# Reordering the last steps of a two-layer graph attention kernel, and merging its score operation, on one core

## The chip, the core and the metric

The program runs on one core of one Trainium2 chip. The metric is the device time of one execution in microseconds (us). TensorE, VectorE, ScalarE, GpSimd and SyncE are called PE, DVE, ACT, POOL and SP below, as in the profile.

## What is computed

4096 rows of 512 features and a 4096 x 4096 matrix `adj` (mostly zero, with values up to 5.42, and filled on the diagonal) go through two layers. Cut to what matters:

```python
h = relu(layernorm(x))                                  # layer 0
a = (h @ Wq + bq) @ (h @ Wk + bk).T / sqrt(512)
x = x + softmax(a + adj + adj) @ (h @ Wv + bv)

h = relu(layernorm(x))                                  # layer 1
wh = h @ weight                                         # 8 heads of 64
e = leaky_relu(awh_i[:, None] + awh_j[None]) + (1 - adj) * -1e10
x = x + einsum('ijh,jhf->ihf', softmax(e, axis=1), wh)
```

In layer 1, 1e10 outweighs everything else, so the softmax of a row puts all its weight on the column where `adj` is largest, unless the two largest are nearly equal. Row i of the result is then `x1[i] + wh[argmax_j adj[i, j]]`. The kernel works this way and has a general branch (`If(general)`) for the other case, which isn't taken with these inputs.

## The kernel before, in words

The 4096 rows are 32 tiles (NT) of 128 rows. The columns are 8 blocks (NB) of 512.

**Prologue.** It multiplies the weights, normalizes the input, and leaves in SBUF the transposed `h` (tile `ht`, 8 MB in blocks of columns, high and low half in float16) and the values `v` (8 MB, in the same way). The left operand of the scores lies in DRAM and is loaded tile by tile (`tb`).

**Main phase** (`main_phase` L226, and SP's own list of steps, L410 to L421). A step works on three tiles at once: the scores of tile t (`tq`), the attention product of tile t-1 (`ta`) and layer 1 of tile t-2 (`tl`). There are 34 steps: the last but one has no scores left, the last has only layer 1 of tile 31. Each matrix product is made of three float16 products (`split_mm` L1025), so every block is 12 matmuls of 128 x 512, whether it is a block of scores, of the attention product, or layer 1 (four chunks). These are called units here. PE's order in a step (L1091) is written out by hand: scores 0 and 1; then for g from 2 to 7 scores g and product g-2 (LAG = 2), with layer 1 behind product 2; then products 6 and 7: 17 units. Scores go to banks 0 to 3 of PSUM, and score g waits until DVE has read score g-4 (`s_done`). The product accumulates in bank 4, layer 1 in bank 6.

**DVE**, for each block of a step (L833): the low half of a block of probabilities (`p_low` L829), the largest `adj` values and their places (MAX8 L868, FIND_INDEX8 L871), score = product + row constant + adj (L873), and its maximum (TENSOR_REDUCE L876). Behind block 7 comes the shift of the softmax (L879, L881), which lets ACT begin the exponentials (L611) of the tile. ACT also writes the high half (L627); SP then turns both halves by a DMA transpose (L333) into one of four slots `pt`, from which PE takes the product. At the start of a step DVE forms `x1`, the result of layer 0 (L849), its statistics (L852, L855), POOL takes the root (`rsqrt`, L489 and L491), DVE normalizes (L885), ACT and DVE write `h1s` (L633, L889), SP turns it by a DMA transpose into `h1t` (L343), PE multiplies it by the layer 1 weights, ACT reads out `whs` (L641), and SP writes it to DRAM (L352).

**The end.** `x1` of each tile goes to DRAM (L348). When the last scores free `ht`, SP reads it back into that space (`x1_all`, `load_x1` L354): 28 tiles within the step of tile 31's scores, one load of four tiles behind each block of scores, two tiles in the next step (L384), and tile 30 at its end (L402). `wh` rows of all tiles but the last are gathered from DRAM by 32 indirect DMAs of POOL (`gather` L530, one of 128 rows each), which begin once `wh` of tile 30 has landed: 7 ahead of tile 31's `rsqrt` (SPLIT), 25 behind it. The space is `v`, freed as the last product goes through it. The last tile's `wh` isn't gathered. It stays in SBUF as `late`, in two float16 halves, and a one-hot matrix adds its rows: a DMA spreads the indices over the partitions, DVE compares (L920). DVE adds `x1` to the gathered rows (`add_x1` L939, twelve tiles ahead of `late`), PE multiplies one-hot and `late` (L1178, two matmuls for a tile, four banks in turn), DVE adds the two (L1019), and SP writes out two tiles at a time (L461).

POOL's queue in the last but one step: the maximum over all rows for the flag of `general` (`reduce_over_rows`, a partition_all_reduce, L541), then `x + bv` for tile 31 (L526), then the root for tile 30.

## Time and profile before

| | |
|---|---|
| three runs | 1688.9, 1692.9, 1697.11 us (median 1692.9) |
| the profiled execution | 1691.82 us, of which 1690.0 us lie between its first and last instruction (the span) |
| mean granted clock of PE | 0.986 of full speed |
| busy share of the span | PE 97%, DVE 71%, ACT 25%, POOL 10% |
| chain that ended last, by engine | PE 86%, DVE 7%, POOL 2%, issue 2%, DMA 2% |
| time between the last block of the attention product and the end of the span | about 61 us |

Times in the rows are counted from the start of the span. A timeline row has the start, the duration, the engine and line, the operation and its tiles, how many instructions follow each other, and in brackets how long the engine had been idle and what ended that. SPq is the time SP spends issuing a DMA. The duration of a matmul in a row is its own latency: 12 of them show 2.75 us but begin every 2.59 us when they follow on one another.

### The profile page before, as it was taken

To read this page: it belongs to the slowest core of one execution; us is meant where nothing else is said; L and a number is where in the kernel's file an instruction comes from. 1 tells how busy PE (TensorE), PEld (TensorE's weight loads), DVE (VectorE), ACT (ScalarE), POOL (GpSimd) and SP (SyncE) were. 2 spreads that over 40 slices of the span, in tenths; PEclk is the share of its full clock that TensorE was granted. 3 is DMA by queue.
4 is the path that set the end of the run, shared out by engine and by line. 5 is a ranking of instruction groups with operands and counts; after the bars stand their busy time and mean duration, and the time that the engine had idled before them with its cause. 6 is when DMAs were issued, how large, how long until landed. Compare 5 with 4: busy or idle time off the path is not lost.

```text
span 1690.0 us, 24283 instructions
## 1 busy us (share of the span) xinstructions
PE 1632.6 (97%) x7433; PEld 732.6 (43%) x7433; DVE 1203.9 (71%) x2507; ACT 424.9 (25%) x942; POOL 170.8 (10%) x189
## 2 busy tenths in 40 slices
PE   7899999999999999999999999999999999999865
PEld 3344444444444444444444444444444444444321
DVE  6888597767777777777777777777777767776537
ACT  3133222222222222222222222222222222222110
POOL 2333300000000000000000000000000000000043
PEclk9999999999999999999999999999999999999977
DMA  7455355555555555555555555555555555554878
GB/s 238 123 161 131 124 150 124 122 119 122 125 126 122 119 123 127 122 130 130 130 130 130 125 123 124 128 120 125 130 130 122 123 119 121 122 127 111 249 187 306
DMA packets 416275, 233.27 MB, mean 138 GB/s; under 512 B 345968, under 2 KB 345968, under 8 KB 416112
## 3 DMA queue, kind: packets, MB, share of 16 engines
q1 hardware_dynamic: 413680, 224.47, 54.8%
q0 software_dynamic: 2560, 8.39, 1.6%
q8 instruction: 15, 0.25, 0.1%
q14 instruction: 20, 0.16, 0.0%
HBM read 115.35 MB, written 33.56 MB: 88 GB/s over the span
## 4 chain that ended last, share of the span: by engine, by line
PE 86%; DVE 7%; POOL 2%; issue 2%; DMA 2%; ACT 0%; SPq 0%; DVEq 0%; POOLq 0%; ACTq 0%
PE bank L1030 86%; POOL v L535 2%; DVE h1t L712 1%; DVE stats L689 1%; DVE rows L700 1%; DVE rows L705 1%; DMA v<-in_L_gnn_Wk_dram 0%; DVE ci L871 0%; DVE cm L868 0%; DVE rows L873 0%; DMA v<-wh_scratch,idx_all 0%; DMA h1t<-h1s 0%; POOL rstd L491 0%; DMA work<-gmat 0%; DVE wijf L762 0%
## 5 line engine op out<-in xcount | busy, mean ns | idle before, releaser
L1030 PE MATMUL bank<-v,work 128*128 128x512 f16 x3072 | 698.3, 381 | 7.0 <-DMA work<-gmat 6.1
L1030 PE MATMUL bank<-ht,tb 128*128 128x512 f16 x3072 | 693.4, 379 | 0.0
L1030 PEld LDWEIGHTS bank<-v,work 128*128 128x128 f16 x3072 | 301.2, 98 | 373.2 <-DMA work<-gmat 8.9
L1030 PEld LDWEIGHTS bank<-ht,tb 128*128 128x128 f16 x3072 | 300.6, 98 | 362.5
L873 DVE SCALAR_TENSOR_TENSOR rows<-bank,r_all,rows 128x512 f32<-128x512 f32 x256 | 189.0, 738 | 204.0 <-PE bank L1030 204.0
L611 ACT ACTIVATE rows<-rows,shift 128x512 f32<-128x512 f32 x256 | 181.5, 709 | 415.2 <-DVE shift L881 415.2
L829 DVE SCALAR_TENSOR_TENSOR gmat<-rows,gmat 128x512 f16<-128x512 f32 x256 | 174.2, 681 | 11.8 <-ACT gmat L627 11.8
L876 DVE TENSOR_REDUCE bmax<-rows 128x1 f32<-128x512 f32 x256 | 175.6, 686 | 8.9
L868 DVE MAX8 cm<-rows 128x8 f32<-128x512 f32 x256 | 175.6, 686 | 0.2 <-DVE r_all L824 0.2
L871 DVE FIND_INDEX8 ci<-cm,rows 128x8 uint32<-128x512 f32 x256 | 175.2, 684 | 0.0
L627 ACT ACTIVATE gmat<-rows 128x512 f16<-128x512 f32 x256 | 154.7, 616 | 11.9 <-DMA work<-gmat 8.7
L641 ACT ACTIVATE whs<-bank 128x512 f32<-128x512 f32 x32 | 19.1, 597 | 393.6 <-PE bank L1030 393.6
L849 DVE SCALAR_TENSOR_TENSOR x<-bank,rinv,xt 128x512 f32<-128x512 f32 x32 | 24.0, 751 | 118.9 <-PE bank L1030 118.9
L1030 PE MATMUL bank<-w1p,h1t 128*128 128x512 f16 x384 | 91.0, 388 | 15.6 <-DMA h1t<-h1s 15.6
L489 POOL TENSOR_SCALAR rstd<-mv 128x1 f32<-128x1 f32 (+1 forms) x40 | 16.9, 422 | 793.4 <-DVE mv L855 745.3
L526 POOL TENSOR_TENSOR xt<-xt,bvb 128x512 f32<-128x512 f32 x32 | 42.2, 1320 | 530.6 <-DMA xt<-in_x_dram 523.3
L1030 PE MATMUL bank<-work,ht 128*128 128x512 f16 x384 | 86.6, 384 | 8.7 <-DVE v L717 5.6
L1030 PE MATMUL bank<-ht,gmat 128*128 (+1 forms) x384 | 84.2, 379 | 0.0
L633 ACT ACTIVATE h1s<-xt 128x512 f16<-128x512 f32 x32 | 20.2, 630 | 247.7 <-DVE xt L885 247.7
L1030 PEld LDWEIGHTS bank<-w1p,h1t 128*128 128x128 f16 x384 | 38.1, 100 | 63.5 <-DMA h1t<-h1s 16.6
L1030 PEld LDWEIGHTS bank<-work,ht 128*128 (+1 forms) x384 | 37.4, 99 | 57.4 <-issue 12.7
L1030 PEld LDWEIGHTS bank<-ht,gmat 128*128 128x128 f16 x384 | 37.5, 98 | 45.3
(92 smaller groups left out, 674.6 us busy)
## 6 DMA issues: line engine op xcount, KB each, us to landing
rows<-in_adj_dram SPq DMA_DIRECT2D x256, 256.0 KB, 3.1
rows<-in_x_dram SPq DMA_DIRECT2D x8, 1024.0 KB, 6.4
tt_scratch<-rows SPq DMA_DIRECT2D x8, 1024.0 KB, 5.2
tb<-tt_scratch SPq DMA_DIRECT2D x32, 256.0 KB, 2.7
xt<-in_x_dram SPq DMA_DIRECT2D x32, 256.0 KB, 3.1
out_dram<-x SPq DMA_DIRECT2D x32, 256.0 KB, 3.3
out_dram<-v SPq DMA_DIRECT2D x16, 512.0 KB, 4.1
wh_scratch<-whs SPq DMA_DIRECT2D x31, 256.0 KB, 3.4
```

Of the source, the lines that this page charges most:

```text
L526: nc.gpsimd.tensor_tensor(xt[:, ta.par], xt[:, ta.par], bvb[:, :], ALU.add).then_inc(xb_ok, 1)
L535: pool.indirect_dma_start(out=gath[:, t], out_offset=None, in_=wh_dram[:, :], in_offset=bass.IndirectOffsetOnAxis(idx_all[:, t:t + 1], 0))\
L611: nc.scalar.activation(rows[:, ta.par, g * BW:(g + 1) * BW], rows[:, ta.par, g * BW:(g + 1) * BW], ACT.Exp, scale=2.0, bias=shift[:, ta.pa ...
L627: nc.scalar.activation(split[:, g % SLOTS, 0], rows[:, ta.par, g * BW:(g + 1) * BW], ACT.Copy, scale=P_UP)\
L633: nc.scalar.activation(h1s[:, 0], xt[:, tl.par], ACT.Relu).then_inc(h1_hi, 1)
L829: nc.vector.scalar_tensor_tensor(split[:, g % SLOTS, 1], rows[:, ta.par, g * BW:(g + 1) * BW], P_UP, split[:, g % SLOTS, 0], ALU.mult, ALU ...
L849: nc.vector.scalar_tensor_tensor(x1[:, :], av_ps[:, :], rinv[:, 0:1], xt[:, tl.par], ALU.mult, ALU.add).then_inc(x1_ok, 1)
L868: link(nc.vector.max(cm[:, g], s))
L871: nc.vector.max_index(ci[:, g], cm[:, g], s)
L873: nc.vector.scalar_tensor_tensor(s, qk_ps[g % 4][:, :], r_all[:, ds(tq.t, 1)], s, ALU.add, ALU.add).then_inc(s_done, 1)
L876: link(nc.vector.reduce_max(bmax[:, g:g + 1], s, AX.X))
L1030: ins = nc.tensor.matmul(dst, a, b, start=first and n == 0 and m == 0, stop=last and n == len(cs) - 1 and m == 2)
```

## The change

Eight things are changed:

1. The score operation L873 and the maximum L876 become one instruction, `tensor_tensor_reduce`, in all 256 blocks. The row constant is left out there and put into the shift, at the cost of one more small operation for each tile.
2. In the step of tile 31's scores, products lie four blocks behind (LAST_LAG) and not two: scores 0 to 4, product 0, layer 1, score 5, product 1, score 6, product 2, score 7, products 3 to 7. The last product goes to bank 5 and not to bank 4.
3. `x1` is read back in loads of two tiles, eight of them from block 4 on in that step, seven in the next. Tile 30 is copied on the chip by ACT.
4. For tiles 30 and 31, PE turns the normalized rows (`turn`, four float32 transposes into bank 7), and ACT and DVE write `h1t` from PSUM, where `h1s` and a DMA transpose were.
5. In the last but one step, DVE writes the low halves of blocks 0 to 4 and the indices ahead of `x1` of tile 30 (before: blocks 0 and 1); PE puts layer 1 of tile 30 behind product 2 of tile 31. ACT does its part of layer 1 behind all eight blocks.
6. `partition_all_reduce` moves behind tile 30's root on POOL. Eight gathers, not seven, lie ahead of tile 31's root. The semaphores of the last gathers count pairs of tiles.
7. The final sum: PE opens a bank with a product that no one reads, DVE writes gathered row + `x1` over it, the one-hot products accumulate onto that, ACT copies the sum out. Five banks in turn, not four.
8. The last two tiles are written out one at a time.

The diff, cut to its core:

```diff
-PRE = 12
+LAST_LAG = 4
+SPLIT = 8
+SEEDS = 5
 SLOTS = 4
 EPS = 1e-5
...
+        def av_of(t):
+            return bank[5] if isinstance(t, int) and t == NT - 1 else bank[4]
+        def turned(tl):
+            return isinstance(tl.t, int) and tl.t >= NT - 2
+        def gathered(t):
+            return (gath_in[t // Q], 16 * Q) if t < 24 else (gath_in[6 + (t - 24) // 2], 32)
+        def read_back(t):
+            return x1_in[t // Q], 32 if t // Q < NG - 1 else 16
...
+                    if load_back and g >= LAST_LAG:
+                        sp.wait_ge(qk_done, NB * tq.t + g)
+                        for n in range(2 * (g - LAST_LAG), 2 * (g - LAST_LAG) + 2):
+                            load_x1(n)
...
+                sp.wait_ge(qk_done, NB * NT)
                 for g in range(NB):
                     if g == NB - 1:
                         send_wh(tl)
                     transpose(ta, g)
-                    if g == 0:
-                        sp.wait_ge(qk_done, NB * NT)
-                        sp.wait_ge(x1_out, 16 * (NT - 2))
-                        load_x1(NG - 1, Q - 2)
-                    if g == 1:
-                        send_x1(tl)
-                    if g == 3:
-                        transpose_h1(tl)
-                    if g == 4:
+                    if g < NB - 1:
+                        if g == NB - 2:
+                            sp.wait_ge(x1_out, 16 * (NT - 2))
+                        load_x1(2 * LAST_LAG + g)
+                    if g == 2:
                         sp.wait_ge(idx16_ok, 1)
                         sp.dma_start(idx_dram, idx16[:, :]).then_inc(idx16_out, 16)
-                sp.wait_ge(x1_out, 16 * (NT - 1))
-                sp.dma_start(x1_all[:, NT - 2], out_rows[NT - 2]).then_inc(x1_in[NG - 1], 16)
-                sp.wait_ge(idx16_out, 16)
-                sp.dma_start(idx_row, idx_dram.rearrange("t p -> (t p)").partition_broadcast(P)).then_inc(idx_row_in, 16)
+                    if g == 3:
+                        send_x1(tl)
+                        sp.wait_ge(p_lo, NB * (NT - 1))
+                        sp.wait_ge(idx16_out, 16)
+                        sp.dma_start(idx_row, idx_dram.rearrange("t p -> (t p)").partition_broadcast(P))\
+                            .then_inc(idx_row_in, 16)
...
             def first_gathers():
+                reduce_over_rows()
...
+            def turn_high(tl):
+                act.wait_ge(turn_mm, tl.t - (NT - 2) + 1)
+                act.wait_ge(wh_mm, tl.t)
+                nc.scalar.activation(tile_of(h1t[:, 0]), turn_ps[:, :], ACT.Relu).then_inc(h1_hi, 1)
...
+                if tl is not None and turned(tl):
+                    if tl.t == NT - 2:
+                        act.wait_ge(x1_ok, NT - 1)
+                        act.wait_ge(qk_done, NB * NT)
+                        nc.scalar.activation(x1_all[:, NT - 2], x1[:, :], ACT.Copy).then_inc(x1_kept, 1)
+                    turn_high(tl)
+                    wh_evict(tl)
...
+            with act.Else():
+                for t in range(NT):
+                    act.wait_ge(fix_mm, t + 1)
+                    nc.scalar.activation(gath[:, t], fix_ps[t % SEEDS][:, :], ACT.Copy).then_inc(sum_ok, 1)
...
+            def seed(t):
+                dve.wait_ge(*gathered(t))
+                if t < NT - 2:
+                    dve.wait_ge(*read_back(t))
+                dve.wait_ge(opened, t + 1)
+                row = x1[:, :] if t == NT - 1 else x1_all[:, t]
+                nc.vector.tensor_tensor(fix_ps[t % SEEDS][:, :], gath[:, t], row, ALU.add).then_inc(seed_ok, 1)
             def step(tq, ta, tl):
-                ahead = 2 if tq is None and ta is not None else 0
+                last = tq is None
+                ahead = 5 if last and ta is not None else 0
                 for g in range(ahead):
                     p_low(ta, g)
+                if last and ta is not None:
+                    idx_out()
...
+                    if ta is None:
+                        for t in range(3):
+                            seed(t)
...
-                        nc.vector.scalar_tensor_tensor(s, qk_ps[g % 4][:, :], r_all[:, ds(tq.t, 1)], s,
-                                                       ALU.add, ALU.add).then_inc(s_done, 1)
-                        dve.wait_ge(s_done, NB * tq.t + g + 1)
-                        link(nc.vector.reduce_max(bmax[:, g:g + 1], s, AX.X))
+                        alone()
+                        nc.vector.tensor_tensor_reduce(s, qk_ps[g % 4][:, :], s, 1.0, LOWEST, ALU.add, ALU.max,
+                                                       bmax[:, g:g + 1]).then_inc(s_done, 1)
                         if g == NB - 1:
-                            settle()
+                            r = r_all[:, ds(tq.t, 1)]
+                            dve.wait_ge(s_done, NB * (tq.t + 1))
                             link(nc.vector.reduce_max(rmax[:, :], bmax[:, :], AX.X))
                             settle()
-                            nc.vector.tensor_scalar(shift[:, tq.par:tq.par + 1], rmax[:, :], -2.0, None,
-                                                    op0=ALU.mult).then_inc(shift_ok, 1)
+                            link(nc.vector.tensor_scalar(rmax[:, :], rmax[:, :], r, None, op0=ALU.add))
+                            settle()
+                            nc.vector.tensor_scalar(shift[:, tq.par:tq.par + 1], r, rmax[:, :], 2.0,
+                                                    op0=ALU.subtract, op1=ALU.mult).then_inc(shift_ok, 1)
...
+                if tl is not None and turned(tl):
+                    if ta is None:
+                        for t in range(3, SEEDS):
+                            seed(t)
+                    dve.wait_ge(h1_hi, tl.t + 1)
+                    nc.vector.scalar_tensor_tensor(tile_of(h1t[:, 1]), turn_ps[:, :], 0.0, tile_of(h1t[:, 0]),
+                                                   ALU.max, ALU.subtract).then_inc(h1_lo, 1)
...
             with dve.Else():
-                for t in range(NT):
-                    if PRE + t < NT:
-                        add_x1(PRE + t)
-                    dve.wait_ge(fix_mm, t + 1)
-                    dve.wait_ge(pre_ok, t + 1)
-                    nc.vector.scalar_tensor_tensor(gath[:, t], fix_ps[t % 4][:, :], 1.0 / LATE_UP, gath[:, t],
-                                                   ALU.mult, ALU.add).then_inc(sum_ok, 1)
+                dve.wait_ge(x1_kept, 1)
+                for t in range(SEEDS, NT):
...
+            def turn(tl):
+                pe.wait_ge(h1_ok, tl.t + 1)
+                for c in range(C):
+                    ins = nc.tensor.transpose(turn_ps[:, c * P:(c + 1) * P], xt[:, tl.par, c * P:(c + 1) * P], ident[:, :])
+                ins.then_inc(turn_mm, 1)
+            def open_bank(t):
+                pe.wait_ge(x1_ok, NT - 1)
+                pe.wait_ge(s_done, NB * NT)
+                if t >= SEEDS:
+                    pe.wait_ge(sum_ok, t - SEEDS + 1)
+                nc.tensor.matmul(fix_ps[t % SEEDS][:, :], w1p[:, 0, 0, 0:P], w1p[:, 0, 0], start=True, stop=False)                    .then_inc(opened, 1)
...
+                        if lag == LAST_LAG and g == NB - 1:
+                            pe.wait_ge(wh_ok, NT - 2)
+                            transpose_argmax()
...
+            step(Tile(0, NT - 1), Tile(0, NT - 2), Tile(0, NT - 3), lag=LAST_LAG)
+            ta, tl = Tile(0, NT - 1), Tile(0, NT - 2)
+            for g in range(NB):
+                product(ta, g)
+                if g == 1:
+                    turn(tl)
+                if g == 2:
+                    pe.wait_ge(idx16_ok, 1)
+                    layer1(tl)
+            for t in range(SEEDS):
+                open_bank(t)
+            turn(ta)
+            layer1(ta)
...
                 for t in range(NT):
-                    if t >= 4:
-                        pe.wait_ge(sum_ok, t - 3)
+                    pe.wait_ge(seed_ok, t + 1)
                     for a in range(2):
-                        ins = nc.tensor.matmul(fix_ps[t % 4][:, :], one_hot[:, t * P:(t + 1) * P], late[:, a],
-                                               start=a == 0, stop=a == 1)
+                        ins = nc.tensor.matmul(fix_ps[t % SEEDS][:, :], one_hot[:, t * P:(t + 1) * P], late[:, a],
+                                               start=False, stop=a == 1)
                     ins.then_inc(fix_mm, 1)
+                    if t >= 1 and t - 1 + SEEDS < NT:
+                        open_bank(t - 1 + SEEDS)
...
```

## Rows read from the trace of the kernel before

**Rows 1.** Page, slices of the span: PE's granted clock in tenths
```profile
PEclk9999999999999999999999999999999999999977
```

**Rows 2.** Windows, a steady step: us, busy us of PE, PEld, DVE, ACT, POOL
```profile
288.00:332.00 44.00, 44.00 (x205) 19.94 (x204) 31.23 (x68) 11.24 (x26) 2.50 (x3) 1.00 0.56 121
```

**Rows 3.** Timeline: the first two steps of the main phase
```profile
207.39 28.65 PE L1030 MATMUL bank<-ht,tb 128*128 128x512 f16 x132
...
227.48 0.73 DVE L873 SCALAR_TENSOR_TENSOR rows<-bank,r_all,rows 128x512 f32<-128x512 f32 x1
...
230.35 0.73 DVE L873 SCALAR_TENSOR_TENSOR rows<-bank,r_all,rows 128x512 f32<-128x512 f32 x1
...
232.23 0.72 ACT L611 ACTIVATE rows<-rows,shift 128x512 f32<-128x512 f32 x1 [23.22 <-DVE shift L881]
...
238.20 4.42 PE L1030 MATMUL bank<-v,work 128*128 128x512 f16 x12 [2.15 <-DMA work<-gmat]
```

**Rows 4.** Page, costliest groups: the score operation and the maximum behind it
```profile
L873 DVE SCALAR_TENSOR_TENSOR rows<-bank,r_all,rows 128x512 f32<-128x512 f32 x256 | 189.0, 738 | 204.0 <-PE bank L1030 204.0
...
L876 DVE TENSOR_REDUCE bmax<-rows 128x1 f32<-128x512 f32 x256 | 175.6, 686 | 8.9
```

**Rows 5.** What touches h1t (ns min/median/max); it is scratch in the prologue
```profile
L712 DVE SCALAR_TENSOR_TENSOR h1t<-rows,whs x32: 677/692/4874, 22.2 to 175.3; 128x512 f32<-128x512 f32 x32
L712 DVE DVE_READ_ACCUMULATOR h1t<-rows,whs x32: 75/77/83, 22.8 to 175.9; 128x1 f32 x16, - x16
...
DMA to landing us min/median/max: 3.3/3.6/7.1
```

**Rows 6.** Timeline: the step of tile 31's scores and the product behind it
```profile
1563.38 0.68 DVE L889 SCALAR_TENSOR_TENSOR h1s<-xt,h1s 128x512 f16<-128x512 f32 x1
...
1566.88 2.76 SPq L343 DMA_TRANSPOSE h1t<-h1s  x1
...
1574.00 2.76 PE L1030 MATMUL bank<-w1p,h1t 128*128 128x512 f16 x12 [2.72 <-DMA h1t<-h1s]
...
1598.49 2.75 PE L1030 MATMUL bank<-v,work 128*128 128x512 f16 x12 [0.90 <-DVE x L849]
...
1601.55 2.76 PE L1030 MATMUL bank<-v,work 128*128 128x512 f16 x12 [0.31 <-DMA work<-gmat]
...
1607.97 5.30 PE L1030 MATMUL bank<-v,work 128*128 128x512 f16 x12 [3.66 <-DMA work<-gmat]
```

**Rows 7.** Timeline and chain: from tile 30's layer 1 to the last gather
```profile
1597.32 0.27 PE L1132 MATMUL bank<-ident,idxf_all 128*32 128x128 f32 x1
...
1601.32 1.25 POOL L526 TENSOR_TENSOR xt<-xt,bvb 128x512 f32<-128x512 f32 x1 [7.31 <-issue]
...
1620.16 1.49 SPq L352 DMA_DIRECT2D wh_scratch<-whs  x1
...
1624.74 1.30 POOL L535 DMA_INDIRECT v<-wh_scratch,idx_all  x1 [21.24 <-PE bank L1030]
...
1629.06 1.28 DVE L920 TENSOR_SCALAR rows<-rows,pcol 128x4096 f16<-128x4096 f16 x1 [9.09 <-DMA rows<-idx_scratch]
...
1630.83 0.75 DVE L849 SCALAR_TENSOR_TENSOR x<-bank,rinv,xt 128x512 f32<-128x512 f32 x1
...
1637.35 1.24 SPq L343 DMA_TRANSPOSE h1t<-h1s  x1
...
1641.97 5.30 PE L1030 MATMUL bank<-w1p,h1t 128*128 128x512 f16 x12 [12.87 <-DMA h1t<-h1s]
...
1649.25 1.90 PE L1178 MATMUL bank<-h1s,rows 128*128 128x512 f16 x8 [1.98 <-DVE h1s L952]
...
1666.22 7.07 DMA v<-wh_scratch,idx_all
```

**Rows 8.** Windows, the last stage; last columns: granted clock, DMA share, GB/s
```profile
1649.20:1690.00 40.80, 24.01 (x64) 5.12 (x64) 31.53 (x52) 0.00 (x0) 13.70 (x15) 0.73 0.87 309
1680.00:1684.00 4.00, 4.00 (x15) 1.48 (x13) 3.90 (x7) 0.00 (x0) 0.00 (x0) 0.75 1.02 376
```

165 lines of the change are left out of this document (90 added, 75 removed).

## The prediction

> **What bounds the kernel now.** I read the slices of the page first: the granted clock stays at its top until the last two of 40 slices [rows 1], so whatever isn't ideal lies at the end. Then a steady step by windows: in 44 us PE is busy for 44.00 and DVE for 31.23 [rows 2]. PE sets the pace there, and no DVE operation that gets shorter can shorten it. A timeline of the start of the main phase shows one hole: PE idles 2.15 us before the first product, and those 12 matmuls take 4.42 us where 12 take 2.75 at the full clock [rows 3, 6]. A timeline of the end shows the rest: PE waits 2.72 us for `h1t` of tile 29, then 0.90, 0.31 and 3.66 us at three blocks of the last product, and the block behind the last hole runs at half clock (5.30 us) [rows 6]. Behind the last product, the chain of waits follows POOL's gathers, the last one's landing (7.07 us) and DVE's sums [rows 7]. In that last stage the DMA engines are 0.87 busy over 40.8 us, and 1.02 when only results are written [rows 8].
>
> **The change, part by part.** Everything is reckoned against the profiled execution (1691.8 us, span 1690.0); the median of the runs is 1.1 us above it, and I put the sum on the median.
>
> *The merged score operation.* 256 times it replaces L873 (738 ns) and L876 (686 ns) [rows 4]. The trace has no such operation. The nearest is an operation that also accumulates: 692 ns and 77 ns for reading the accumulator [rows 5]. I take 0.75 + 0.08 us. The lowest bound is 0.68 in all, the highest twice L873 plus 0.08, 1.55 us. In steady steps the gain is nothing: PE is the cover, with 12.8 us to spare in a step, so nothing would be lost there either unless the operation took about 3.0 us (0.74 + 0.69 + 12.8/8, less 0.1).
>
> *The first step.* It has scores only, and DVE is slower than PE: L873 comes every 2.87 us (227.48 to 230.35), a unit of PE every 2.59 (11 of them in 28.65) [rows 3]. A block costs DVE 0.61 us less, 2.27, so PE leads. Eight units end at 207.39 + 20.7 = 228.1; DVE's last merged operation starts some 0.2 later, and with the maximum over blocks, the added small operation (0.2) and the shift, the exponentials begin at 229.8, not 232.23. The first turned block lands 2.4 us earlier, and PE, which had waited 2.15, needn't wait. Then the clock needn't fall: 4.42 - 2.75 = 1.67. Together -3.8.
>
> *The step of tile 31's scores.* Layer 1 of tile 29 comes two products (5.2 us) earlier on PE, at 1571.28 - 5.18 = 1566.1. Its input comes earlier too: three maxima fewer ahead of L889 (3 x 0.61), and no read-back between it and the DMA transpose, since the loads now begin with block 4. L889 then starts at 1561.55. The low half, block 3's transpose (1.24 to issue) and the rest of SP's queue put the issue at 1564.35. Landing takes 3.6 (median) to 7.1 (this very one, behind loads) [rows 5, 6]. That is 1568.0 to 1571.5, a stall of 1.9 to 5.4 us against 2.72. I take 1.9, as loads no longer lie ahead: -0.9, bound +2.6.
>
> *The cover of the last product.* From the last score to the first turned block of tile 31 the chain shift, exponential, halves and DMA takes 8.9 us: three units (7.8) and most of the 0.90 wait. Five units, 13.0 us, now cover it, and bank 5 takes away the wait for L849. The 3.66 us hole has another cause: blocks 2 and on stood behind `x1` and the root on DVE, and the root stood behind the partition_all_reduce on POOL, which shows as 7.31 us of "issue" ahead of L526 [rows 7]. Five low halves ahead of `x1` fill all four slots. The holes go, 4.87 us, and the slow block, 5.30 - 2.75 = 2.55: -7.4. The reduce costs nothing behind the root: the flag isn't needed for 25 us, and the gathers not for 13. Four float32 transposes are added; the one in the trace took 0.27 [rows 7]: +1.1. Layer 1 of tile 30 costs PE the same. Its work on ACT stands behind the eighth high half, which needs the turned block 3; if this lands at 7.1 instead of 3.6, PE would wait 1 us.
>
> *`x1` of tile 31.* L849 stood behind the one-hot comparison, which began 1.77 us before it as the product ended [rows 7]. The indices now leave two blocks earlier and it is over by then: -1.5. With the above, `x1` of tile 31 moves by -0.9 - 7.4 + 1.1 - 1.5 = -8.7, from 1630.83 to 1622.1.
>
> *From there to the first one-hot product.* Before: 18.4 us (1630.83 to 1649.25). The DMA transpose goes, 1637.35 to 1641.97, 4.6 us. Four transposes come, 1.1 at full and 2.2 at half clock, of which I take 1.5, and five seeds (some 0.69 each, as L876) beside the root and the turn, of which the last must wait for eight gathers to land: 0.3. Layer 1 stays at the 5.30 us of a half clock, since PE still idles ahead of it. Net -2.8: the first one-hot product begins 11.5 us earlier, at 1637.7.
>
> *The gathers.* `wh` of tile 30 left SP at 1620.16 and the first gather began 4.6 later [rows 7]. Product 7 of tile 30 ended at 1597.6 (1598.49 less the idle 0.90 [rows 6]) and now ends 0.9 earlier. Two units, the turn and two more units make 11.5 us, read-out and issue 0.9, landing 4.6: gathers begin at 1613.6, 11.1 earlier, and the last is issued at 1655.1. The seven read-backs now stand between SP's transposes, 0.6 us of issue each; a transpose is issued four units (10.4 us) before its use, which covers 7.1 of landing.
>
> *The last stage.* A tile cost DVE two operations; now one DVE, one ACT and three matmuls work side by side in five banks, some 0.75 us a tile, so 24 us for 32. That isn't the bound. The DMA engines are: 0.87 x 40.8 = 35.5 us of work at full share (12.6 MB), and the change takes none of it away, for the gathers lead the first one-hot product by 24.1 us as they did before (24.5). I add 2.5 us, in which the first results aren't there yet or only the last transfer runs: 38.0, against 40.8: -2.8. The floor is 35.5, the ceiling 40.8, or more if PE binds (below).
>
> Sum: -3.8 - 11.5 - 2.8 = -18.1; 1692.9 - 18.1 = 1674.8.
>
> **Rivals.** *The merged operation runs at half rate*, 1.55 us. A block of the first step then costs DVE 3.0 us. The exponentials begin 1.2 later than now, so the hole grows to 3.4 us and the clock falls as before: +1.2 for -3.8. L889 isn't earlier in step 31, 1.6 more of stall. Together 6.6 worse: 1681.4. For it: the operation does the work of two in one pass, and none like it is in the trace. Against: accumulating cost only 77 ns [rows 5]. The Trainium skill (Vector Engine (DVE) Microarchitecture Reference, "Points that are easy to get wrong") says that an operation of this family with two sources in SBUF that aren't bf16 runs at half throughput, for want of a port to read the accumulator. By that rule L712, which has just that, should take some 1.4 us; its median is 692 ns, so the trace disagrees, and here one source is in PSUM. Chance 0.13.
>
> *PE binds the last stage.* A tile now needs three matmuls, not two. At half clock one takes 0.43 us (5.30 for 12 less the last one's own latency), so 32 tiles take 41 us, some 44 with start and end. The clock there was 0.73 on the mean [rows 8]. It happens if the clock stays down after the layer 1 product. 6 us worse: 1681. Against: before, the first one-hot products ran at full clock (8 in 1.90 us [rows 7]). Chance 0.10.
>
> *Faster yet*: no stall in step 31 (-1.9), layer 1 of tile 31 at full clock (-2.5), DMA at its floor (-2.5): 1668. Chance 0.15.
>
> *Read-backs jam the last product*: transposes landing over 10 us after issue, both for the slots and for `wh`, with either rival above: about 1687, within 0.5%. Chance 0.06.
>
> *Slower*: DVE becomes the bound of every step. The point is 3.0 us for a merged operation. Beyond it, each 0.1 us costs 8 x 0.1 us in each of 31 steps, 25 us. At 3.2 us, it is 50 - 5: 1738. For it: an operation unknown to the trace. Against: it would have to be four times as slow as anything else on 512 columns. Chance 0.04.
>
> **How the numbers follow.** The forecast has 0.52. A measurement can tell about 0.5% from no change, so faster means below 1684.4: 0.52 + 0.13 + 0.10 + 0.15 = 0.90; same 0.06; slower 0.04. The range takes in the stall's bound (+2.6), the floor and the ceiling of the last stage, and the half-rate and PE rivals: 1667 to 1683.
>
> **What would show it.** L873's successor at 0.75 us and PE with no hole at 236 us; a PE wait of about 2 us before layer 1 of tile 29; none over 1 us in the last product; first gather near 1610 (with the head's 3.8 off), first one-hot product near 1634, last gather near 1651, end near 1672; DMA share above 0.9 in the last stage. The forecast is wrong if DVE's idle time in steady steps has gone, if PE waits for `work` in the last product, or if DMA idles in the last stage while PE or ACT is busy throughout.

## The result and the profile after

The changed kernel takes 1681.68 us (median of 5 executions, 1680.08 to 1682.87) against 1692.9; the ratio is 0.9936, with a 95% interval of 0.9916 to 0.9956. It is faster by 11.2 us, where 18.1 were forecast: inside the range, and 6.9 us short. The profiled execution took 1681.68 us, its span 1679.8.

Two groups of the page first; the columns after the count are total us, mean ns of one, and idle time ahead of them.

```profile
L936 DVE CUSTOM_DVE_ANT_0 rows<-bank,rows 128x512 f32<-128x512 f32 x256 | 174.6, 682 | 346.1 <-PE bank L1088 346.0
...
L874 DVE SCALAR_TENSOR_TENSOR gmat<-rows,gmat 128x512 f16<-128x512 f32 x256 | 195.6, 764 | 4.2 <-ACT gmat L667 4.2
```

The merged operation costs 682 ns, and another 83 for reading its accumulator. Together that is 0.77 us, where the two operations that it replaces took 1.42 [rows 4]. In a steady step DVE is now busy for 26.39 us, where it was 31.23 [rows 2], and PE is busy for all 44.00 as before, so that nothing is gained there:

```profile
288.00:332.00 44.00, 44.00 (x206) 19.94 (x204) 26.39 (x68) 11.23 (x26) 2.30 (x3) 1.00 0.58 124
```

The low halves (L874) show a mean of 764 ns; why, these runs don't tell, and PE covers it.

The timeline of the same kernel, in the order of time, from the start of the main phase to the first one-hot product:

```profile
207.81 28.65 PE L1088 MATMUL bank<-ht,tb 128*128 128x512 f16 x132
236.29 2.75 PE L1088 MATMUL bank<-v,work 128*128 128x512 f16 x12
...
1563.65 2.76 PE L1088 MATMUL bank<-w1p,h1t 128*128 128x512 f16 x12 [1.11 <-DMA h1t<-h1s]
...
1597.44 0.60 PE L1162 MATMUL bank<-ident,xt 128*128 128x128 f32 x4
...
1599.25 4.16 SPq L351 DMA_TRANSPOSE work<-gmat  x1
...
1603.06 13.11 PE L1088 MATMUL bank<-v,work 128*128 128x512 f16 x60
1603.26 0.60 ACT L653 ACTIVATE whs<-bank 128x512 f32<-128x512 f32 x1 [4.53 <-PE bank L1088]
1604.21 3.04 SPq L351 DMA_TRANSPOSE work<-gmat  x1
...
1605.32 0.39 POOL L562 PARTITION_ALL_REDUCE redall<-red  x1 [9.91 <-issue]
...
1607.92 0.47 SPq L370 DMA_DIRECT2D wh_scratch<-whs  x1
...
1613.41 1.30 POOL L556 DMA_INDIRECT v<-wh_scratch,idx_all  x1 [7.70 <-issue]
...
1616.27 0.75 DVE L912 SCALAR_TENSOR_TENSOR x<-bank,rinv,xt 128x512 f32<-128x512 f32 x1 [8.15 <-PE bank L1088]
...
1617.91 0.18 DVE L918 BATCH_NORM_AGGREGATE mv<-stats 128x2 f32<-128x6 f32 x1 [0.16 <-DVE stats L915]
...
1622.51 0.94 POOL L556 DMA_INDIRECT v<-wh_scratch,idx_all  x1 [0.30 <-issue]
1630.68 0.25 POOL L510 TENSOR_SCALAR rstd<-mv 128x1 f32<-128x1 f32 x1 [7.23 <-issue]
...
1632.25 1.12 PE L1162 MATMUL bank<-ident,xt 128*128 128x128 f32 x4 [15.00 <-DVE xt L950]
...
1634.78 5.30 PE L1088 MATMUL bank<-w1p,h1t 128*128 128x512 f16 x12 [1.42 <-DVE h1t L961]
...
1642.06 1.04 PE L1281 MATMUL bank<-h1s,rows 128*128 128x512 f16 x4 [1.97 <-DVE h1s L1014]
```

The reader is to see three things. The hole at the head and the slow block behind it are gone [rows 3], and so are the holes of the last product [rows 6]: the block at 236.29 and the 60 products from 1603.06 have no idle time ahead of them, and 12 products take 2.75 us or less. SP takes 4.16 and 3.04 us over two transposes, so that `wh` of tile 30, ready on ACT at 1603.86, leaves at 1607.92. And the root of tile 31 (L510) begins at 1630.68, though its statistics were ready at 1618.09 and POOL's eighth gather was over at 1623.45: 7.23 us of "issue", in which POOL waits for nothing that the profile shows. PE meanwhile idles for 15.00 us.

Windows of the last stage:

```profile
1641.00:1679.80 38.80, 25.98 (x91) 7.66 (x91) 18.95 (x28) 19.20 (x33) 19.38 (x17) 0.80 0.94 343
1656.00:1664.00 8.00, 7.36 (x32) 2.30 (x32) 6.82 (x11) 5.97 (x10) 6.41 (x5) 1.00 1.04 411
```

From the first one-hot product to the end it takes 37.7 us against 40.8 [rows 8], with the DMA engines 0.94 busy, and full in its middle.

The prologue, which no experiment touches, doesn't always take as long. In the traces the first score product of the main phase begins at 204.5 us (e5, e11, e12), at 205.3 (e7), or between 207.4 and 208.7 (all others). Single times show the same two groups: the four of e11 are 1666.25, 1666.69, 1670.04 and 1670.78 us. Medians of a few executions carry that. So the traces below are also compared from the first score product of the main phase (207.39 in the trace of before, 207.81 after) on. In the two rows here, a product of the prologue waits 1.74 us in the trace of the changed kernel

```profile
39.06 5.34 PE L1088 MATMUL bank<-work,ht 128*128 128x512 f16 x24 [1.74 <-DVE gmat L794]
```

and 0.29 in that of e5 below, where it starts 3.35 us earlier:

```profile
35.71 5.34 PE L1088 MATMUL bank<-work,ht 128*128 128x512 f16 x24 [0.29 <-DVE gmat L794]
```

All the kernels in one table. Each ratio is to runs of the kernel before on the same chip (medians of 1690.6 to 1692.9 us). The middle columns are us from the first score product to `x1` of tile 31, to the first one-hot product and to the end of the span; the last is from the one-hot product to the end. Each stands on one trace of its kernel. How far such a number repeats shows where kernels share code: `x1` comes at 1408.4 to 1408.9 in ten of them (after, e1, e2, e5, e6 and e8 to e12), but the first one-hot product at 1427.6 in e10 and 1425.6 in e12, which have the same code until then. A difference of 1 or 2 us in the last three columns is weak evidence.

| kernel | median us | ratio to before | x1(31) | one-hot | end | last stage |
|---|---|---|---|---|---|---|
| before | 1692.9 | | 1423.4 | 1441.9 | 1482.6 | 40.8 |
| after | 1681.68 | 0.9936 [0.9916, 0.9956] | 1408.5 | 1434.3 | 1472.0 | 37.7 |
| e1 reduce back | 1674.65 | 0.9903 [0.9888, 0.9919] | 1408.4 | 1425.5 | 1463.8 | 38.3 |
| e2 tick | 1674.59 | 0.9896 [0.988, 0.9912] | 1408.8 | 1427.1 | 1465.6 | 38.4 |
| e3 two operations | 1688.55 | 0.9978 [0.9966, 0.9989] | 1416.1 | 1440.6 | 1479.1 | 38.5 |
| e4 merge only | 1685.5 | 0.9966 [0.9955, 0.9977] | 1416.5 | 1434.0 | 1475.3 | 41.3 |
| e5 late loads | 1667.14 | 0.9863 [0.9845, 0.988] | 1408.4 | 1422.0 | 1460.4 | 38.5 |
| e6 split 4 | 1672.66 | 0.9889 [0.9873, 0.9904] | 1408.4 | 1420.7 | 1461.8 | 41.2 |
| e7 lag 2 | 1684.1 | 0.9958 [0.9944, 0.9971] | 1413.0 | 1438.5 | 1476.3 | 37.8 |
| e8 half the writes | 1676.1 | 0.9904 [0.9888, 0.992] | 1408.8 | 1434.7 | 1468.2 | 33.5 |
| e9 late loads, split 4 | 1671.59 | 0.9875 [0.9856, 0.9894] | 1408.4 | 1420.5 | 1461.5 | 41.0 |
| e10 narrow seeds | 1673.95 | 0.9894 [0.9877, 0.991] | 1408.9 | 1427.6 | 1464.8 | 37.2 |
| e11 all loads late | 1668.36 | 0.9867 [0.9847, 0.9887] | 1408.4 | 1422.3 | 1459.9 | 37.6 |
| e12 narrow, half | 1668.53 | 0.987 [0.9848, 0.9893] | 1408.4 | 1425.6 | 1457.6 | 32.0 |

In this measure the forecast was 1482.6 - 18.1 = 1464.5, and the changed kernel ends 7.5 us later.

### The profile page after: what moved, and what is told of

Read it like the earlier page. It is cut to its first block, busy times and chain, and to the rows that moved or that the text cites. A ratio compares the mean times of both kernels' runs of the same rounds, so it can differ in the third digit from the quotient of the medians.

```text
span 1679.8 us, 24688 instructions
## 1 busy us (share of the span) xinstructions
PE 1631.6 (97%) x7473; PEld 735.8 (44%) x7473; DVE 1029.7 (61%) x2507; ACT 444.7 (26%) x975; POOL 171.9 (10%) x189
## 4 chain that ended last, share of the span: by engine, by line
PE 88%; DVE 5%; POOL 2%; issue 2%; DMA 1%; SPq 1%; ACT 0%; POOLq 0%; DVEq 0%; ACTq 0%
PE bank L1088 87%; POOL v L556 2%; DVE h1t L757 1%; DVE stats L734 1%; DVE rows L745 1%; DVE rows L750 1%; SPq L351 1%; DMA v<-in_L_gnn_Wk_dram 1%; DMA v<-wh_scratch,idx_all 0%; POOL rstd L512 0%; DVE wijf L807 0%; DMA wh_scratch<-whs 0%; DVE v L762 0%; DMA h1t<-h1s 0%; DVE h1t L843 0%
## 5 line engine op out<-in xcount | busy, mean ns | idle before, releaser
L936 DVE CUSTOM_DVE_ANT_0 rows<-bank,rows 128x512 f32<-128x512 f32 x256 | 174.6, 682 | 346.1 <-PE bank L1088 346.0
L874 DVE SCALAR_TENSOR_TENSOR gmat<-rows,gmat 128x512 f16<-128x512 f32 x256 | 195.6, 764 | 4.2 <-ACT gmat L667 4.2
L510 POOL TENSOR_SCALAR rstd<-mv 128x1 f32<-128x1 f32 (+1 forms) x40 | 16.8, 419 | 893.9 <-DVE mv L918 838.2
L547 POOL TENSOR_TENSOR xt<-xt,bvb 128x512 f32<-128x512 f32 x32 | 41.3, 1291 | 470.5 <-DMA xt<-in_x_dram 470.5
L640 ACT ACTIVATE h1s<-xt 128x512 f16<-128x512 f32 x30 | 18.9, 630 | 205.3 <-DVE xt L950 205.3
L1088 PEld LDWEIGHTS bank<-work,ht 128*128 (+1 forms) x384 | 37.3, 99 | 57.5 <-issue 12.5
L1088 PEld LDWEIGHTS bank<-ht,gmat 128*128 128x128 f16 x384 | 37.6, 98 | 45.3
L633 ACT ACTIVATION_READ_ACCUMULATOR rows<-rows,shift 128x1 f32 x256 | 47.9, 187 | 0.0
```

The lines of the kernel that those rows point to most:

```text
L547: nc.gpsimd.tensor_tensor(xt[:, ta.par], xt[:, ta.par], bvb[:, :], ALU.add).then_inc(xb_ok, 1)
L633: nc.scalar.activation(rows[:, ta.par, g * BW:(g + 1) * BW], rows[:, ta.par, g * BW:(g + 1) * BW], ACT.Exp, scale=2.0, bias=shift[:, ta.pa ...
L640: nc.scalar.activation(h1s[:, 0], xt[:, tl.par], ACT.Relu).then_inc(h1_hi, 1)
L874: nc.vector.scalar_tensor_tensor(split[:, g % SLOTS, 1], rows[:, ta.par, g * BW:(g + 1) * BW], P_UP, split[:, g % SLOTS, 0], ALU.mult, ALU ...
L936: nc.vector.tensor_tensor_reduce(s, qk_ps[g % 4][:, :], s, 1.0, LOWEST, ALU.add, ALU.max, bmax[:, g:g + 1]).then_inc(s_done, 1)
L1088: ins = nc.tensor.matmul(dst, a, b, start=first and n == 0 and m == 0, stop=last and n == len(cs) - 1 and m == 2)
```

## The experiments

The first theory, A: the reduce and what it brings, which the forecast put at nothing behind the root, costs the missing 7 us.

**e1, the reduce ahead of the last-but-one step again.**

```diff
 def first_gathers():
-    reduce_over_rows()
...
-main_phase(pool, step, (step_n,), (2,), between=first_gathers)
+main_phase(pool, step, (step_n,), (2,), before=reduce_over_rows, between=first_gathers)
```

> The changed kernel with one thing undone: POOL's partition_all_reduce stands ahead of the last but one step again, as before the change. Theory A (POOL reloads code: an instruction without tiles stands ahead of the reduce and another ahead of the first tensor operation behind it, and the second one cost the 7.2 us of idle ahead of tile 31's root at 1630.68): the reload now falls between the reduce (about 1583) and tile 30's root (1594.5), where POOL is idle; tile 31's root follows the eighth gather at once, the first one-hot product comes 6 to 7 us earlier than 1642.1, and the span is 5 to 7 us shorter than 1679.8. Theory B (POOL waits for its own gathers, or DVE's seeds hold it off): the idle time ahead of tile 31's root stays at 7 us, and the span stays.

1674.65 us; POOL's timeline, with the first one-hot product:

```profile
1583.49 0.39 POOL L562 PARTITION_ALL_REDUCE redall<-red  x1 [32.58 <-DVE red L987]
1590.99 1.26 POOL L547 TENSOR_TENSOR xt<-xt,bvb 128x512 f32<-128x512 f32 x1 [7.11 <-issue]
...
1623.06 0.45 POOL L510 TENSOR_SCALAR rstd<-mv 128x1 f32<-128x1 f32 x1
...
1633.87 1.45 PE L1280 MATMUL bank<-h1s,rows 128*128 128x512 f16 x4 [1.97 <-DVE h1s L1013]
```

The 7.11 us are still there. They now lie ahead of an operation that nobody waits for, and the root of tile 31 follows the eighth gather without idle time: A holds. The one-hot product comes 8.8 us earlier from the first score product and the end 8.2, somewhat more than the 6 to 7 and 5 to 7 expected: the first gather comes 1.0 us earlier as well.

**e2, one tiny POOL operation behind the reduce**, everything else as in the change.

```diff
     nc.gpsimd.partition_all_reduce(redall[:, :], red[:, :], P, RMAX).then_inc(redall_ok, 1)
+    nc.gpsimd.tensor_scalar(tick[:, :], mhalf[:, 0:1], 1.0, None, op0=ALU.mult)
```

> The changed kernel with one small operation of one column added on POOL right behind the partition_all_reduce. Theory A (reload): the 7 us move from tile 31's root to this operation, which lies in the 7.7 us in which POOL waits for wh of tile 30 to land; the span is 5 to 7 us shorter than 1679.8, and the first gather is at most 1 us later. Theory B (gathers or seeds hold POOL off): the added operation costs under 1 us and the 7 us ahead of tile 31's root stay.

1674.59 us; POOL's timeline:

```profile
1605.30 0.38 POOL L563 PARTITION_ALL_REDUCE redall<-red  x1 [9.77 <-issue]
1612.70 0.26 POOL L564 TENSOR_SCALAR tick<-mhalf 128x1 f32<-128x1 f32 x1 [7.02 <-issue]
1613.97 1.30 POOL L557 DMA_INDIRECT v<-wh_scratch,idx_all  x1 [1.00 <-PE bank L1090]
```

So the price isn't the reduce's place in itself. The first built-in tensor operation behind the reduce pays 7.0 us, and the gathers in between don't: they went ahead of it in the changed kernel. Put where POOL idles anyway, the tiny operation pays it for the root. An operation was added and the kernel is 7 us faster.

The records of POOL also show what begins the 7 us: two instructions MODIFY_POOL_CONFIG of under 0.1 us each. They stand at 1623.52 and 1623.56 in the changed kernel, ahead of the root and behind the eighth gather, at 1605.64 and 1605.68 in e2, ahead of the tiny operation, and at 1583.84 and 1583.88 in e1, ahead of L547. Each time, the first tensor operation begins 7.1 to 7.2 us later.

The Trainium skill (GPSIMD Engine Reference, section 2.1 Instruction dispatch) says that the first call of a freshly loaded POOL kernel pays a load of code of about 6 us, with no instruction in the profile. The trace agrees with the kind, at 7.0 to 7.2 us; that the way back from the reduce to the built-in operations pays as well is this case's finding.

**e3, the score operation split again.** This and e4 take the change's first part away from the rest, and the rest away from it.

```diff
-nc.vector.tensor_tensor_reduce(s, qk_ps[g % 4][:, :], s, 1.0, LOWEST, ALU.add, ALU.max, bmax[:, g:g + 1])
+nc.vector.tensor_tensor(s, qk_ps[g % 4][:, :], s, ALU.add)
+nc.vector.reduce_max(bmax[:, g:g + 1], s, AX.X)
...
```

> The changed kernel with the merged score operation split into two again (sum, then maximum), nothing else. Theory A (the merge pays only where DVE leads): the hole of 2.2 us ahead of the first product and the half clock behind it come back, 3.8 us, and the stall ahead of layer 1 of tile 29 grows from 1.1 to about 2.9; the span is 4 to 7 us longer than 1679.8; steady steps stay at 44.03 us. Theory B (the merge is worth nothing): within 1 us of it.

1688.55 us. PE's timeline:

```profile
238.32 4.45 PE L1088 MATMUL bank<-v,work 128*128 128x512 f16 x12 [1.98 <-DMA work<-gmat]
...
1569.49 4.45 PE L1088 MATMUL bank<-w1p,h1t 128*128 128x512 f16 x12 [3.15 <-DMA h1t<-h1s]
```

The hole at the head is back, with its slow block, and `h1t` of tile 29 comes 3.15 us late, and this block too takes 4.45 us where 12 take 2.75; in a window around it (1568 to 1575) the granted clock is 0.76. Together the end comes 7.1 us later, as A has it.

**e4, the kernel before with the merged operation alone.**

```diff
-nc.vector.scalar_tensor_tensor(s, qk_ps[g % 4][:, :], r_all[:, ds(tq.t, 1)], s, ALU.add, ALU.add)
-nc.vector.reduce_max(bmax[:, g:g + 1], s, AX.X)
+nc.vector.tensor_tensor_reduce(s, qk_ps[g % 4][:, :], s, 1.0, -3.0e38, ALU.add, ALU.max, bmax[:, g:g + 1])
...
```

> The kernel before with the merged score operation alone. Theory A: -3.8 us from the first product, and some 1.5 to 2.7 us from a shorter stall ahead of layer 1 of tile 29, which was 2.72: -4 to -6.5 us against 1690.0. Theory B (the merge is worth nothing): within 1 us of 1690.0.

1685.5 us. PE's timeline:

```profile
1603.04 2.76 PE L1032 MATMUL bank<-v,work 128*128 128x512 f16 x12 [3.17 <-DMA work<-gmat]
...
1635.58 4.50 PE L1032 MATMUL bank<-w1p,h1t 128*128 128x512 f16 x12 [13.21 <-DMA h1t<-h1s]
...
1642.05 3.15 PE L1180 MATMUL bank<-h1s,rows 128*128 128x512 f16 x8 [1.97 <-DVE h1s L954]
```

The merged operation alone gives 7.3 us, measured from the first score product, or 6.7 of the span, a little more than the 6.5 that A allowed. The holes of the last product stay, but the block behind the longest now takes 2.76 us and not 5.30 [rows 6]: this slow block goes by the merge alone already, at a hole of 3.17 us in place of 3.66. The reordering alone (e3 against before) gives 3.5 us, and the two parts add up to 10.8, where both together gave 10.6. Its first one-hot product comes as early as the changed kernel's (1434.0 and 1434.3): the reordering moved `x1` by 8.0 us, and the root that waited on POOL took that away again (25.8 us from `x1` to the one-hot product, against 17.5 here). What was left of it is the last stage, 3.6 us shorter, and an end 3.3 us earlier.

**e5, e1 with the last four read-backs behind the eighth transpose.** Now the second miss: SP's queue ahead of `wh`.

```diff
-if g < NB - 1:
-    if g == NB - 2:
-        sp.wait_ge(x1_out, 16 * (NT - 2))
+if g < 3:
     load_x1(2 * LAST_LAG + g)
...
+sp.wait_ge(x1_out, 16 * (NT - 2))
+for g in range(3, NB - 1):
+    load_x1(2 * LAST_LAG + g)
```

> The changed kernel with the reduce back ahead of the step (as e1_reduce_back, span 1672.2) and the last four read-backs of x1 moved behind the eighth transpose of the last product. Theory A (the read-backs fill SP's queue: transposes there took 3 us to issue instead of 1.25, and wh of tile 30, ready near 1604, was sent only at 1607.1): wh is sent at most 0.5 us after it is ready, the first gather comes 2 to 3 us earlier than 1612.95, and the span is 1 to 3 us shorter. Theory B (the transposes are slow to issue by themselves, or by the load of the indices): issue times stay near 3 us and the span stays within 1 us.

1667.14 us, the fastest so far. The timeline:

```profile
1600.46 0.34 SPq L370 DMA_DIRECT2D wh_scratch<-whs  x1
...
1603.66 1.29 POOL L557 DMA_INDIRECT v<-wh_scratch,idx_all  x1 [11.59 <-issue]
...
1626.45 1.04 PE L1281 MATMUL bank<-h1s,rows 128*128 128x512 f16 x4 [1.97 <-DVE h1s L1014]
```

`wh` leaves SP as soon as it is ready, and the first gather begins 3.2 us behind its issue, not 5.5 as in the changed kernel. From the first score product, the first gather comes 5.4 us earlier than in e1 (1399.2 against 1404.6) and the end 3.4 us. Of the 5.4, SP's earlier issue of `wh` is 2.7; the rest is that the first gather follows that issue after 3.2 us, and after 5.8 in e1. The other 4 of the 7.5 us between the medians are the prologue's: these two traces differ there by 3.9. What SP spends on the three transposes ahead of `wh` (times in ns, min/median/max) falls from 7.37 us in e1, the first line, to 5.76 here, the second:

```profile
L351 SPq DMA_TRANSPOSE work<-gmat x3: 1392/2917/3064, 1596.6 to 1603.4; - x3
L351 SPq DMA_TRANSPOSE work<-gmat x3: 1232/1247/3279, 1593.0 to 1597.9; - x3
```

**e6, e1 with tile 31's root behind four gathers, and the seeds behind the operands of layer 1.**

```diff
-SPLIT = 8
+SPLIT = 4
...
-if ta is None:
-    for t in range(3):
-        seed(t)
...
+if ta is None:
+    for t in range(4):
+        seed(t)
...
```

> As e1_reduce_back, with four gathers and not eight ahead of tile 31's root, and DVE's five seeds moved behind the layer 1 operands of tile 31 (the fifth behind the low half of late). Theory A (the way to the first one-hot product bounds the start of the last stage, and POOL's queue of gathers is on it): tile 31's root starts near 1618.5 and not at 1623.1, the first one-hot product 4 to 5 us earlier than 1633.9, the span 2 to 5 us shorter than 1672.2. Theory B (the gathers and the DMA engines bound the end whatever that product does): the first one-hot product is earlier and the span within 1 us of 1672.2.

1672.66 us. The list of waits of the last stage (total us, times, longest):

```profile
DVE bank L888 <- DMA v<-wh_scratch,idx_all: 11.2, 5, 5.2
...
PE bank L1279 <- DVE bank L888: 6.4, 3, 3.6
```

The first one-hot product comes 4.8 us earlier than in e1, the end 2.0. The rest comes back as waits for gathered rows: 11.2 us on DVE. The last gather is issued at the same time as in e1 (1447.9 and 1447.6 from the first score product). Starting the last stage earlier than the data was worth less than half of itself here.

**e7, the products two blocks behind the scores again.**

```diff
...
-step(Tile(0, NT - 1), Tile(0, NT - 2), Tile(0, NT - 3), lag=LAST_LAG)
+step(Tile(0, NT - 1), Tile(0, NT - 2), Tile(0, NT - 3))
```

> The changed kernel with the products again two blocks behind the scores in the step of tile 31, the rest as changed (bank 5, five low halves ahead). Theory A (four blocks of cover are what closes the holes of the last product): layer 1 of tile 29 has no stall (-1.1), the first block of the last product waits 1 to 3 us for its transpose and later blocks wait too, 3 to 6 us in all; the span is 2 to 5 us longer than 1679.8. Theory B (bank 5 and the low halves ahead did it): no hole over 1 us, the span within 1 us of 1679.8.

1684.1 us. PE's timeline:

```profile
1600.32 2.75 PE L1088 MATMUL bank<-w1p,h1t 128*128 128x512 f16 x12 [1.95 <-issue]
...
1607.69 10.53 PE L1088 MATMUL bank<-v,work 128*128 128x512 f16 x48 [2.03 <-DMA work<-gmat]
```

The stall for `h1t` of tile 29 is gone, and the last product has four waits for turned blocks, 3.0 us in all, and 1.95 us of issue. Its first block has none, where A expected 1 to 3 us. `x1` of tile 31 comes 4.5 us later. So two more scores ahead are worth 4.5 us net of their stall.

**e8, the final result of every second pair of tiles isn't written.** That part of the result is left out: 3.67 MB of writes.

```diff
-for n in range(NT // 2 - 1):
+for n in range(0, NT // 2 - 1, 2):
     sp.wait_ge(sum_ok, 2 * (n + 1))
...
```

> The changed kernel, in which the final result of every second pair of tiles (all but the last pair) isn't written: 3.67 MB fewer in the last stage, everything else as it was. Theory A (the DMA engines bound the last stage): their share falls, gathers are issued every 1.25 us again and not every 1.58, the last one before 1661, and the span is 7 to 9.5 us shorter than 1679.8. Theory B (POOL's gathers go in step with DVE's seeds, and their pace bounds it): gathers stay at 1.58 us, the last one near 1664, and only its landing gets shorter, 2 to 5 us. Theory C (banks and ACT bound it): within 1 us.

1676.1 us. POOL's timeline of it, in which the gathers still come 1.58 to 1.59 us apart:

```profile
1655.87 1.28 POOL L556 DMA_INDIRECT v<-wh_scratch,idx_all  x1 [0.30 <-issue]
1657.46 1.28 POOL L556 DMA_INDIRECT v<-wh_scratch,idx_all  x1 [0.30 <-issue]
```

and a window with the DMA share at 0.93:

```profile
1664.00:1672.00 8.00, 5.88 (x23) 1.51 (x21) 3.78 (x7) 5.28 (x9) 3.47 (x3) 1.00 0.93 321
```

The last stage shrinks by 4.2 us, from 37.7 to 33.5; 3.67 MB at the 411 GB/s of the full window would be 8.9. I took this for theory B, that the gathers set the pace. e10 and e12 were to settle it.

**e9, e5 and e6 together.**

> The kernel with the reduce back ahead of the last-but-one step and the last four read-backs late (1667.1 us), and in it the early root: tile 31's root on POOL behind four gathers instead of eight, and the seeds behind the operands of layer 1. Theory A (x1 to the first one-hot product is what counts): the first one-hot product comes some 4 us earlier, and so does the end: 1663. Theory B (the last gather sets the end, and the gathers already run back to back): the end moves by less than 1.5 us, 1666 to 1668, while PE waits longer for seeds.

1671.59 us; its trace has the late prologue. From the first score product it ends at 1461.5, e5 at 1460.4: B's side, with the first one-hot product 1.5 us earlier. A's 4 us are not there. POOL's timeline tells why the early root doesn't help: in POOL's queue it waits 5.72 us for the statistics of `x1` and holds up the fifth gather. The last gather then comes 2.7 us later than in e5.

```profile
1619.09 0.23 POOL L511 TENSOR_SCALAR rstd<-mv 128x1 f32<-128x1 f32 x1 [5.72 <-DVE mv L918]
```

**e10, e1 with seeds of 64 columns.** 448 of 512 columns of the gathered row and of `x1` are left out of the result.

```diff
-nc.vector.tensor_tensor(fix_ps[t % SEEDS][:, :], gath[:, t], row, ALU.add)
+nc.vector.tensor_tensor(fix_ps[t % SEEDS][:, 0:64], gath[:, t, 0:64], row[:, 0:64], ALU.add)
```

> The kernel with the reduce back (1674.7 us), with each seed adding 64 columns instead of 512; the other 448 columns of the gathered row and of x1 are left out of the result. PE, ACT and the transfers have the same work. Theory B (the gathers' 1.58 us comes from POOL being held up by the seeds' two-operand adds on DVE): the gathers return to 1.25 us all the way through, the last one is issued some 4 to 6 us earlier than 1656.0, and the end comes 4 to 6 us earlier: 1669 to 1671. Theory C (the gathers are slow because the DMA engines are full): they stay at about 1.58 us and the end moves by less than 1.5 us.

1673.95 us. POOL's timeline:

```profile
1651.58 0.95 POOL L556 DMA_INDIRECT v<-wh_scratch,idx_all  x1 [0.30 <-issue]
1652.83 0.95 POOL L556 DMA_INDIRECT v<-wh_scratch,idx_all  x1 [0.30 <-issue]
```

and a window of it:

```profile
1656.00:1664.00 8.00, 6.11 (x24) 1.70 (x22) 1.10 (x6) 5.63 (x10) 0.00 (x0) 1.00 1.04 409
```

Half of theory B is shown and half falls. The gathers are back at 1.25 us to the end, with the DMA engines just as full: in this kernel it is the wide adds on DVE that stretch them to 1.58, not the transfers. From the first score product, the last gather is issued 1.3 us earlier than in e1 although the first came 1.6 later. Yet the stage is only 1.1 us shorter, and the end is 1.0 us later than in e1, not 4 to 6 earlier. That the full DMA engines take over there is the likely reason; e12 bears on it. The Trainium skill (GPSIMD Engine Reference, section 1 Specifications) has POOL's interfaces to SBUF shared with VectorE, with contention when a VectorE instruction has two SBUF inputs. A seed has two, and the trace agrees as far as the seeds of 512 columns do hold up the gathers here.

Two SBUF inputs and 512 columns alone don't do it, though. In e6, six such adds back to back leave the gathers at 0.95 us each, 1.25 apart:

```profile
1654.10 3.82 DVE L888 TENSOR_TENSOR bank<-v,ht 128x512 f32<-128x512 f32 x6 [3.04 <-DMA v<-wh_scratch,idx_all]
...
1655.34 0.94 POOL L556 DMA_INDIRECT v<-wh_scratch,idx_all  x1 [0.30 <-issue]
```

and so do the adds of the kernel before, which have the same two inputs, write to SBUF and take turns with a sum from PSUM:

```profile
1655.98 0.95 POOL L535 DMA_INDIRECT v<-wh_scratch,idx_all  x1 [0.30 <-issue]
1656.13 0.68 DVE L945 TENSOR_TENSOR v<-v,ht 128x512 f32<-128x512 f32 x1
```

In the gathers looked at one by one, those that stayed short beside such adds in e6 began within 0.01 us of an add (1654.09, 1655.34, 1656.59), and the long ones of e1 and of the changed kernel (1643.35, 1644.91; 1654.50, 1656.09) began in the middle of one, as did one of 1.26 us in e6 (1648.77). Whether that decides it, no run tests.

**e11, e1 with all seven read-backs behind the eighth transpose.**

> The kernel with the reduce back, with all seven read-backs of the last product behind its eighth transpose (with the last four: 1667.1 us). Theory D (each read-back issued between transposes holds up SP and the landing of the transposes): the three transposes that still took 2.0 us to issue come down to 1.3, no PE wait in the last product, and the time is 1664 to 1666. Theory E (the last four were all that stood in the way of wh): the same 1666 to 1668, or worse if the read-backs now delay the gathers' landings: first one-hot product with a wait for a seed that waits for read-back data, up to 1670.

1668.36 us, 1459.9 from the first score product, against e5's 1460.4. The same three transposes take 5.73 us to issue, as much as in e5 (5.76):

```profile
L351 SPq DMA_TRANSPOSE work<-gmat x3: 1246/2186/2295, 1591.7 to 1597.3; - x3
```

Theory D falls, and E stands: the three read-backs that e5 had left between the transposes aren't what slows them. What does stays open. A rival that no run tests is the load that spreads the indices (`rows<-idx_scratch`). SP issues it at 1591.06 here, at 1592.50 in e5 and at 1596.31 in the changed kernel, and all the slow transposes of the last product (2.2 us and more) begin within 8 us behind it. In the kernel before, it comes behind all of them (1623.79), and none takes over 1.29 us.

**e12, e10 and e8 together, on e1.** Both parts of the result are left out.

> The kernel with the reduce back (1674.7 us), with both cuts together: the seeds add 64 of 512 columns, and the final result of every second pair of tiles isn't written (3.67 MB fewer); both parts are left out of the result. The last stage took 38.3 us there, 37.2 with narrow seeds alone, 33.5 with fewer writes alone. Theory F (two bounds lie close together: first the DMA engines at 410 GB/s, and behind them the gathers, which the adds on DVE stretch from 1.25 to 1.58 us): now neither holds, the gathers come every 1.25 us to the end, and the stage takes 29 to 31 us, the end comes at 1665 to 1668. Theory G (only the transfers count, and the pace of the gathers never does): the stage stays at 33 to 34 us, 1669 to 1671.

1668.53 us, the median of three executions from 1663.95 to 1669.1. A fourth took 4477.85 us and is left out; the trace is of another execution and doesn't explain it. A window:

```profile
1648.00:1656.00 8.00, 7.71 (x32) 2.24 (x30) 2.10 (x9) 6.04 (x11) 2.25 (x3) 1.00 0.99 357
```

The stage takes 32.0 us, between F's 29 to 31 and G's 33 to 34. Against e10's 37.2, from which it differs by the writes alone, these are worth 5.2 us. Against e8's 33.5 the gathers' pace would be worth 1.5 us, but e8 has the reduce in another place, so this is a rough figure. Transfers come first. Beyond them PE looks like the next bound, busy for 7.71 of these 8 us, and for 8.00 of 8 us in e1 (1648 to 1656); no run takes work off it.

## Why the prediction was right, and short

**The sign, the range and most steps held.** In us from the first score product:

- Steady steps: no gain forecast, none measured.
- The head: -3.8 forecast, -4.0 measured (the first 12 products of `work` end 31.23 us behind the start, not 35.23).
- The merged operation: 0.75 + 0.08 taken, 0.68 + 0.08 measured. The half-rate rival is out, the DVE-bound rival too. The rule of the Trainium skill that was weighed there (Vector Engine (DVE) Microarchitecture Reference, "Points that are easy to get wrong") speaks of two sources in SBUF; with one in PSUM, as here, this case shows the full rate.
- The stall in step 31: 1.9 forecast, 1.11 measured. e7 shows what the two blocks pay back. The forecast put the saving at 0.9 where its own 2.72 less 1.9 makes 0.8.
- The last product: no hole, as forecast; the turn costs 0.4 us of PE's time (1597.44 to 1597.88), not 1.1. The 0.27 us that the forecast took four times is the latency of one matmul, and four in a row follow each other faster. The slow block, 2.55 of the 7.4 us put down to the cover, goes by the merge alone (e4). `x1` of tile 31 moved by 15.0 us, forecast 12.5 (8.7 and the head's 3.8). The stall's 0.8 and the turn's 0.7 are 1.5 of the 2.5. Layer 1 of tile 30, which the forecast let cost the same, took 0.3 us more before (1613.07 to 1615.99, 2.92 us for a unit of 2.59), and the head gave 0.2 more; the rest isn't taken apart.
- The last stage: -2.8 forecast, -3.0 measured (-2.5 in e1). That the transfers bound it is borne out: e8 and e12 show that fewer writes shorten it by 4.2 and 5.2 us; e6, e9 and e10 that an earlier start or shorter seeds do little for the end. The pace and the start of the gathers count too. In the seven kernels with the same last stage (after, e1, e2, e3, e5, e7, e11), the end comes 15.5 to 16.3 us behind the issue of the last gather. The PE rival priced a clock that stays down, with 41 us for 32 tiles. The granted clock is 0.50 from 1645 to 1651 but 1.00 from 1651 to 1664, so it didn't come about.

**The step that failed** is the one sentence "The reduce costs nothing behind the root: the flag isn't needed for 25 us, and the gathers not for 13." It asked who waits for the reduce's result. Nobody on the path does: DVE's operations for the flag wait for it, and are done 8 us before `x1` of tile 31. It should have asked who pays for the 7.31 us that stand in [rows 7] ahead of L526, and which operation that would be in the new order: the next built-in operation of POOL, the root of tile 31, on the path. The step from `x1` of tile 31 to the first one-hot product was to shrink by 2.8 us and grew by 7.4, from 18.4 to 25.8. With the reduce back (e1) it is 17.1, 1.5 more than forecast, since the root stands behind eight gathers (to 1623 us, its statistics ready at 1618.6), for which the forecast had no term; `x1`, 2.5 us ahead of its forecast, makes up for that. So the one-hot product is at 1425.5 (forecast 1441.9 - 15.3 = 1426.6) and the end at 1463.8 (forecast 1464.5). e1 and e2, by two routes, show that this one term is what was missing.

**What was luck.** That 1681.7 lies inside the range 1667 to 1683 is luck. The range reached so far up for the stall, the last stage, and the half-rate and PE rivals (1681.4 and 1681), and none of these came; the 7.2 us that did come had no place in it. And that e1 ends within 0.7 us of the forecast rests on misses that cancel: `x1` was 2.5 us better, the way from there to the one-hot product 1.5 us worse, and the last gather, forecast at 1443.9 from the first score product, was issued at 1447.6 (1456.2 in the changed kernel), while the end followed it after 16.2 us and not after 20.6.

**The second miss** is smaller, and cost nothing by itself: gathers were to begin 14.9 us earlier (11.1 and the head's 3.8) and began 11.8 earlier, since `wh` stood 4.1 us in SP's queue. The prediction gave each read-back 0.6 us of issue and each transpose 1.24; two transposes took 4.16 and 3.04. What makes them slow stays open (e11). e5 shows what it hides: 3.4 us, once the wait on POOL is out of the way.

The medians say much the same as the traces: without the wait on POOL the same kernel takes 1674.65 us (e1) or 1674.59 (e2), 16.6 and 16.7 less than the kernel before in the same rounds (1691.25), where 18.1 were forecast. That the first two agree so well with the 1674.8 of the forecast is in part due to its higher starting point, 1692.9.

## What to carry to other kernels

When a special operation of POOL is moved, ask which ordinary operation comes next on POOL: here it paid some 7 us each time, and a one-column operation put there in idle time paid it instead. Start a last stage early only as far as its data lead: in e6 the end came 2.0 us earlier for a start 4.8 earlier, and in e9 nothing came of it, while sending the first input of the transfers sooner (`wh`, ahead of loads that nobody waits for yet) brought the first gather 5.4 us and the end 3.4 us forward. When one engine's queue holds both gathers and a small operation that waits, look which of them holds up the other. Compare small edits from a fixed point of the trace, and not by the median alone, where the part before that point varies, and look how far two traces of the same code agree there.
